# Adjacency blocks 1 to 11 loaded as 2 MB transfers with 16 KB rows, six raw slots, and a reordered VectorE and end stage

**Profiler page.** One profiled execution on the slowest core, in us unless ns is written; L12 is line 12 of the kernel. 1 busy time (PEld: TensorE's weight loads), 2 busy tenths in 40 slices (PEclk: granted clock), 3 DMA queues, 4 the chain that ended last, 5 costly groups with the idle time before them and its releaser, 6 DMA issues.

```text
span 161.3 us, 3261 instructions; the slowest of 8 cores (159.4 to 161.3 us)
## 1 busy us (share of the span) xinstructions
PE 139.8 (87%) x1175; PEld 117.9 (73%) x1175; DVE 115.4 (72%) x405; ACT 109.6 (68%) x168; POOL 26.0 (16%) x50
## 2 busy tenths in 40 slices
PE   6797839969699997699999697999998999999750
PEld 5696727847588876588888586888886888887530
DVE  0449496295839296989896989964968994338891
ACT  3007579298779956968969685999798899161130
POOL 2000200400070000053000050040003400024271
PEclk9999996999999999999999999999999999999998
DMA  4999999999999999999999999999999980000305
GB/s 101 237 311 299 343 340 302 332 363 324 328 333 350 329 344 341 333 321 353 345 299 331 285 302 347 357 318 333 369 329 347 335 309 14 4 0 0 129 7 135
DMA packets 7794, 43.88 MB, mean 272 GB/s; under 512 B 864, under 2 KB 1120, under 8 KB 3680
## 3 DMA queue, kind: packets, MB, share of 16 engines
q1 hardware_dynamic: 7776, 43.65, 82.1%
HBM read 42.60 MB, written 1.05 MB: 271 GB/s over the span
## 4 chain that ended last, share of the span: by engine, by line
PE 35%; DMA 34%; ACT 10%; DVE 9%; issue 4%; SPq 2%; POOL 2%; ACTq 0%; POOLq 0%
DMA raw<-in_adjT 34%; PE banks L763 31%; ACT mask L432 7%; ACT G L413 2%; PE banks L244 2%; DVE junk_dve L485 2%; DVE G L525 2%; DVE y L254 2%; DVE stats L259 1%; SPq L318 1%; ACT banks L423 1%; PE banks L749 1%; PE banks L229 1%; DVE Zf L602 1%; POOL e L380 1%
## 5 line engine op out<-in xcount | busy, mean ns | idle before, releaser
L763 PE MATMUL banks<-G,mask 128*128 128x257 f16 x1024 | 119.1, 275 | 7.4 <-ACT mask L432 6.5
L763 PEld LDWEIGHTS banks<-G,mask 128*128 128x128 f16 x1024 | 99.6, 98 | 24.6 <-issue 7.5
L432 ACT ACTIVATE mask<-raw,step_bias 128x1024 f16<-128x1024 int32 x62 | 67.6, 1143 | 14.8 <-DMA raw<-in_adjT 14.8
L380 POOL TENSOR_TENSOR e<-euler,above 128x4 f32<-128x4 f32 (+1 forms) x15 | 17.5, 1180 | 107.3 <-DVE above L510 107.3
L525 DVE SCALAR_TENSOR_TENSOR G<-x_all,e,G 128x256 f16<-128x256 f32 x64 | 26.7, 480 | 9.5 <-ACT G L413 9.5
L413 ACT ACTIVATE G<-x_all,e 128x256 f16<-128x256 f32 x64 | 27.2, 499 | 7.0 <-POOL e L380 4.9
L485 DVE CUSTOM_DVE_ANT_0 junk_dve<-x_all,wd 128x256 bf16<-128x256 f32 x60 | 21.7, 419 | 0.0
L533 DVE TENSOR_SCALAR banks<-banks,e 128x257 f32<-128x257 f32 x28 | 11.7, 484 | 10.1 <-PE banks L763 7.4
L552 DVE TENSOR_TENSOR xsum<-xsum,x_all 128x1024 f32<-128x1024 f32 x14 | 17.0, 1217 | 0.0
L423 ACT ACTIVATE banks<-banks,e 128x257 f32<-128x257 f32 x28 | 10.7, 439 | 1.5 <-PE banks L763 1.5
L236 ACT ACTIVATE ZT<-banks 128x256 f32<-128x256 f32 x8 | 3.1, 383 | 12.3 <-PE banks L229 11.0
(11 more groups left out here) (64 smaller groups left out, 65.8 us busy)
## 6 DMA issues: line engine op xcount, KB each, us to landing
raw<-in_adjT SPq DMA_DIRECT2D x32, 1024.0 KB, 16.8
x_all<-in_x_nodes SPq DMA_DIRECT2D x16, 512.0 KB, 17.5
out<-y SPq DMA_DIRECT2D x1, 512.0 KB, 3.0
row_consts<-in_W_b SPq DMA_DIRECT2D x1, 384.5 KB, 22.9
att_WT<-in_WT SPq DMA_DIRECT2D x1, 259.0 KB, 3.7
out<-y SPq DMA_DIRECT2D x1, 256.0 KB, 3.1
out<-y SPq DMA_DIRECT2D x2, 128.0 KB, 2.5
```

Source lines behind the costliest of these rows:

```text
L380: nc.gpsimd.tensor_tensor(e[:, cols], euler[:, 0:JT + with_factor], above[:, cols], ALU.pow).then_inc(e_set, 1)
L432: nc.scalar.activation(mask[:, n % MSK, at], raw[:, n % RAW, at], ACT.Sigmoid, bias=step_bias[:, 0:1], scale=200.0).then_inc(mask_set, 1)
L763: return nc.tensor.matmul(bank(h * IT + i)[:, 0:E1], mask[:, n % MSK, at:at + P], g_slot(b)[:, t, part, 0:E1], start=(b == 0 and t == 0 an ...
```

**Timings so far.**

| what | before |
|---|---|
| median of 3 runs | 161.94 us (161.91 to 162.76) |
| the profiled execution: its own time / its span | 163.16 us / 161.3 us |
| busy: PE, PEld, DVE, ACT, POOL | 139.8, 117.9, 115.4, 109.6, 26.0 us |
| the chain that ended last | PE 35%, DMA 34%, ACT 10%, DVE 9%, issue 4% |
| idle of ACT before masks, ended by the loads of raw | 14.8 us, 12 times |
| idle of PE ended by masks / by diag (the top's broadcast) | 6.5 us, 6 times / 5.1 us, 5 times |
| loads of raw | 32 of 1024 KB, 16.8 us from issue to landing (median) |
| DMA packets | 7794, 43.88 MB |

**Computes.**

```
H = X @ W_fc + b_fc                                  # X 8192 x 256, W_fc 256 x 256
scores = (H @ w_att[:d])[:, None] + (H @ w_att[d:])[None, :] + b_att
scores = where(A > 0, scores, -1e9)                  # A 8192 x 8192 int32
alpha = softmax(scores, axis=1)
out = layernorm(X + alpha @ H)
```

**Modification.** Four parts. Blocks 1 to 11 are read in one transfer of 2 MB each, with a 16 KB row for a partition (the layout in HBM puts a block's two halves beside each other for all blocks); blocks 0 and 12 to 15 stay in two transfers of 1 MB. There are six raw slots; a block's transfer takes two neighbouring ones and waits until both are free; both its masks wait for the one transfer. Node loads that stood between the two halves are issued ahead of the pair. On VectorE, the scores and the top of a step come ahead of the lower halves of the next block. At the end, the first half's transposes and products are put one and two steps earlier in TensorE's queue, ScalarE normalises row tiles 0 to 5 (before: 4 and 5), and VectorE does the sums of tiles 4 to 7 ahead of most of the last steps of those tiles.

```diff
-TRANSPOSE_STEP, PROJECT_STEP = 1, 3
-RAW, MSK, GR = 5, 6, 4
+TRANSPOSE_STEP, PROJECT_STEP = 0, 1
+RAW, MSK, GR = 6, 6, 4
+WHOLE_BLOCKS = range(1, 12)
...
+WHOLE = {AT[(b, 0)] for b in WHOLE_BLOCKS}
+RAW_SLOT = {n: (n - 1 if n - 1 in WHOLE else n) % RAW for n in range(1, NCH)}
...
-            return raw_in[n % RAW], 16 * (n // RAW + (n % RAW > 0))
+            return raw_in[RAW_SLOT[n]], 16 * RAW_COUNT[n]
...
-            return IT <= r < RT - 2
+            return r < RT - 2
...
             for n, (b, h) in enumerate(CHUNKS):
+                if n - 1 in WHOLE:
+                    continue
+                last_chunk = n + (n in WHOLE)
                 if n:
-                    for q in LOADED_AT[n]:
+                    for q in LOADED_AT[n] + (LOADED_AT[last_chunk] if n in WHOLE else []):
                         load_nodes(q)
-                if n == RAW:
+                if last_chunk > RAW:
+                    sp.wait_ge(*mask_made(last_chunk - RAW))
+                if n in WHOLE and n >= RAW or n == RAW:
                     sp.wait_ge(mask0_set, JT)
-                elif n > RAW:
-                    sp.wait_ge(*mask_made(n - RAW))
...
+                elif n in WHOLE:
+                    sp.dma_start(raw[:, n % RAW:n % RAW + HALVES, :].rearrange("p s w -> p (s w)"), adjT[b]).then_inc(raw_in[n % RAW], 16)
...
-                if n == NCH - 2:
-                    for r in range(2):
-                        transposed(act, fast, r)
-            for r in range(2, RT):
+            for r in range(IT):
                 transposed(act, fast, r)
+                if r == IT - 1:
+                    normalise_act(act, fast, 0)
+            normalise_act(act, fast, 1)
+            normalise_act(act, fast, 2)
             for r in range(IT, RT):
-                if on_act(r):
-                    normalise_act(act, fast, r)
+                transposed(act, fast, r)
+                if r == IT + 1:
+                    normalise_act(act, fast, IT - 1)
+            normalise_act(act, fast, IT)
+            normalise_act(act, fast, IT + 1)
...
+                for q in SCORED_IN[n]:
+                    scores(q)
+                if n in TOP_STARTS:
+                    start_top(TOP_STARTS[n])
                 if n + 1 in OPENED:
                     after = OPENED[n + 1]
                     if after in SEG_START:
                         rescale_low(segment_of(after))
                     low(after)
-                for q in SCORED_IN[n]:
-                    scores(q)
-                if n in TOP_STARTS:
-                    start_top(TOP_STARTS[n])
...
-            for r in range(IT - 1):
+            for r in range(IT):
                 end_of(dve, fast, r)
-                if r:
-                    normalise_dve(dve, fast, r - 1)
-            for r in range(IT, RT):
+            for r in range(IT, RT - 1):
                 sums(r)
                 reciprocal(dve, fast, r)
-                if r == IT:
-                    end_of(dve, fast, IT - 1)
-                    normalise_dve(dve, fast, IT - 2)
-                elif r == IT + 1:
-                    normalise_dve(dve, fast, IT - 1)
-                else:
-                    end_of(dve, fast, r - 2)
+            residual(dve, fast, IT)
+            sums(RT - 1)
+            reciprocal(dve, fast, RT - 1)
+            moments(dve, fast, IT)
+            deviation(dve, fast, IT)
+            end_of(dve, fast, IT + 1)
             end_of(dve, fast, RT - 2)
...
-                if 0 <= step - PROJECT_STEP < IT - 1:
+                if 0 <= step - PROJECT_STEP < IT:
                     project(pe, fast, step - PROJECT_STEP)
...
-                if i == 0:
-                    project(pe, fast, IT - 1)
...
-            "adjT": np.ascontiguousarray(edges.transpose(2, 0, 4, 3, 1)).reshape(NB, HALVES, P, CW),
+            "adjT": np.ascontiguousarray(edges.transpose(2, 4, 0, 3, 1)).reshape(NB, P, HALVES * CW),
```

More of the change, by code:

```diff
@@ L52 @@
 PARTS = 2
+WHOLE = {AT[(b, 0)] for b in WHOLE_BLOCKS}
+RAW_SLOT = {n: (n - 1 if n - 1 in WHOLE else n) % RAW for n in range(1, NCH)}
+RAW_COUNT = {n: sum(m not in WHOLE and m % RAW == RAW_SLOT[n] for m in range(1, n) if m - 1 not in WHOLE)
+                + sum(m % RAW == RAW_SLOT[n] for m in WHOLE if m <= n)
+                + (RAW_SLOT[n] == n % RAW and n not in WHOLE) for n in range(1, NCH)}
 WARM_UP, WARM_ON, WARM_LAST = 23, 24, 24
@@ L285, in normalise_act @@
         def normalise_act(act, f, r):
-            act.wait_ge(f.shift_set, r - IT + 1)
+            act.wait_ge(f.shift_set, r + 1)
             nc.scalar.activation(y[:, r, :], y[:, r, :], ACT.Identity, bias=shift_out[:, r:r + 1],
@@ L315, in _, with edges @@
             ahead = sp.mark_branch_hint_location()
+            def edges(b, h):
+                return adjT[b][:, h * CW:(h + 1) * CW]
             def load_nodes(q):
@@ L323, in _ @@
             for n, (b, h) in enumerate(CHUNKS):
+                if n - 1 in WHOLE:
+                    continue
+                last_chunk = n + (n in WHOLE)
                 if n:
-                    for q in LOADED_AT[n]:
+                    for q in LOADED_AT[n] + (LOADED_AT[last_chunk] if n in WHOLE else []):
                         load_nodes(q)
-                if n == RAW:
+                if last_chunk > RAW:
+                    sp.wait_ge(*mask_made(last_chunk - RAW))
+                if n in WHOLE and n >= RAW or n == RAW:
                     sp.wait_ge(mask0_set, JT)
-                elif n > RAW:
-                    sp.wait_ge(*mask_made(n - RAW))
                 if n == 0:
-                    sp.dma_start(raw[:, 0, :], adjT[b, h]).then_inc(raw0_in, 16)
+                    sp.dma_start(raw[:, 0, :], edges(b, h)).then_inc(raw0_in, 16)
                     for q in LOADED_AT[0]:
                         load_nodes(q)
+                elif n in WHOLE:
+                    sp.dma_start(raw[:, n % RAW:n % RAW + HALVES, :].rearrange("p s w -> p (s w)"), adjT[b]).then_inc(raw_in[n % RAW], 16)
                 else:
-                    sp.dma_start(raw[:, n % RAW, :], adjT[b, h]).then_inc(raw_in[n % RAW], 16)
+                    sp.dma_start(raw[:, n % RAW, :], edges(b, h)).then_inc(raw_in[n % RAW], 16)
                 if n == ROW_LOADS_AFTER:
@@ L351, in _ @@
                             sp.wait_ge(gen_raw_used, n - 1)
-                        sp.dma_start(raw[:, n % 2, :], adjT[step % NB, h]).then_inc(gen_raw_in[n % 2], 16)
+                        sp.dma_start(raw[:, n % 2, :], edges(step % NB, h)).then_inc(gen_raw_in[n % 2], 16)
                 store(sp, slow, 0, RT, gen_stored)
```

**Predicted.** Loads set the pace to about 100 us, so the end is chunk 20's arrival plus TensorE's remaining work and the last steps. +3.1 - 1.9 - 0.7 - 2.0 = -1.5 us gave 160.4 us, 8 in 10 between 157.8 and 163.2.

**Outcome.** Run time went up by 1.0%.

The changed kernel took 164.05 us (median of 6 runs, 163.78 to 164.45) beside 162.32 us of the kernel before on the same chip: a ratio of 1.0103, with an interval of 1.0069 to 1.0136. It is 1.7 us slower. All medians and ratios are of runs in the chip's fast state; one run of the changed kernel on the second chip, at 180.79 us, was not and is left out.

A forecast was written before the change was run, and what follows sets the result against it.

The forecast's parts named there:

- the first half of a block waits for the second: At block 10, chunk 20 lands only with chunk 21, so TensorE's last run begins 3.1 us later.
- a rate gain of 2%, or 1.9 us over the 94 us of loading: Loads ahead of chunk 20: longer rows estimated to raise the DMA rate 2%, saving 1.9 us.
- The 5% from which the 2% was taken: Loads: 342 GB/s in the stretch with few node loads, 326 with more, a difference of 5%.
- the wait of a broadcast that the scores' order removes: Tops of steps: with scores ahead of the lower halves, the 0.74 us wait for diag goes; -0.7 us.
- the end stage: End: VectorE loses four normalisations and the 1.03 us wait for Zf shrinks; put at 2.0 us saved.
- The sixth slot: Load issue: the sixth slot lets loads be issued earlier, which brings nothing since the queue never ran dry.
- The other side: Rows no faster, lower halves hold TensorE back: +3.1 - 2.0 = +1.1 us, 163.0 us; slower given 0.26.
- rows that move no faster: Loads, within the strongest opposing case: 16 KB rows bring no rate gain, so the 1.9 us saving is absent.
- lower halves that hold TensorE back: Steps, within the same opposing case: lower halves, now behind the scores, hold TensorE back by about a microsecond.

The follow-up runs named there:

- the edges' part alone: Kernel before with only 2 MB transfers with 16 KB rows for blocks 1 to 11, six raw slots and the HBM layout; 168.45 us, ratio 1.0207.

**Why the prediction was wrong.**

The forecast was 160.4 us, a gain of 1.5 us; measured was a loss of 1.7 us (164.05 us beside 162.32 us).

**The main cause: the first half of a block waits for the second.** That a transfer of 2 MB makes the first half's mask wait for the second megabyte was seen, and sized at 3.1 us at block 10, whose arrival was taken for the last that holds TensorE up. The size was right: in the kernel before, the second half of block 10 landed 3.05 us behind the first (medians of the cores), and in the changed kernel TensorE started that block 3.06 us later in the profile. With two transfers of 1 MB in the pair's place, and everything else of the change kept, the kernel took 0.9904 of the time before; when the masks of both halves were then made to wait for both, it took 1.0034. So that wait alone is worth 1.3%, 2.1 us. It is less than the 4.2 us by which it moved TensorE's work on block 10. Part of the difference is that with early halves TensorE waits again between 110 and 150 us, for masks and for ScalarE's copies of transposed sums, 0.9 us in the median core, where with joint masks it waits for under 0.1 us; the rest was not traced.

**The step that failed: "a rate gain of 2%, or 1.9 us over the 94 us of loading".** The rate was about right: 338 GB/s where the kernel before had 331 between 60 and 100 us, and 1.0 to 1.3% more than with 8 KB rows in the same 2 MB transfers. (The 5% from which the 2% was taken were those of one core; over all cores the two stretches ran at 331 and 337.5 GB/s.) What failed is the step from rate to arrival. A mask waits for the last of the sixteen parts of a transfer. At block 10 the middle part landed 0.9 us sooner than in the kernel before and the last one 0.3 us later, so of the 1.9 us nothing came. The cause is that with 16 KB rows the parts land further apart: between 60 and 95 us of the loading the last part came 3.1 us behind the middle one, where it had been 1.7 us. Put back to 8 KB rows with all else kept, the middle part of block 10 landed 1.2 us later, the last part 0.8 us sooner, and the kernel took 165.86 us against 166.54 us, so the rows gained nothing and may have cost 0.4%. The Trainium skill says in "DMA: Bandwidth & Descriptors", section "Why a DMA increments its semaphore by 16 and not by 1", that a transfer runs on up to 16 engines that finish independently; the landings here agree, 2.8 us from the first to the last in the kernel before and 4.0 us in the changed kernel, as means over all loads. It says in "Perfetto Trace Analysis", section "DMA Optimizations", that larger DMA sizes saturate HBM bandwidth better, with steps up to 8 KB as its example; the 1 to 2% more GB/s agree, and the time went the other way.

**Sum of the edges' part.** Forecast at +3.1 - 1.9 = +1.2 us, it measured +2.07% when it was put alone on the kernel before, 3.4 us of 164.7 us. The wait makes 1.3% of this. The transfer of 2 MB with 16 KB rows makes about 0.8%: that is what lies between the changed kernel (1.0115) and the one with joint masks and two transfers of 1 MB (1.0034). How the 0.8% divide between the size and the rows stays open.

**The other parts: direction right, size somewhat too large.** The forecast gave 2.7 us to them: 0.7 us for the wait of a broadcast that the scores' order removes, 2.0 us for the end stage. In the profiles, from the start of block 10 to the last normalisation it was 58.5 us before and 56.0 us after: 2.4 us. In the kernel's time it was less: with the edges' part alone it took 1.0207, with all parts 1.0103 and 1.0115, about 1.0% or 1.6 us. The wait for the broadcast's input did go, from 5.1 us to 0.4 us in sum, but all of it ahead of block 10 was hidden by the loads, as forecast. The end stage, from the small matmuls ahead of chunk 28 to the last normalisation, went from 28.5 us (129.84 to 158.39 us) to 27.1 us (131.89 to 159.02 us): 1.4 us, not 2.0. The forecast took VectorE for what sets the pace to the last normalisation. With its work lightened, GpSimd set it: it worked off the inverse deviations of four row tiles without a pause for the last 4.4 us, at 1.3 us for a tile, and began on them only when VectorE had done the last sum. That an earlier start would bring the missing 0.6 us is argued; no run moved it.

**What is left.** In the two profiles +3.06 - 2.43 = +0.6 us was measured where -1.5 us was forecast, and the rate's 1.9 us make nearly all of that difference. The rest of the measured 1.7 us lies between executions (the profiled one of the kernel before took 163.16 us, its median is 162.32 us), and its cause stays open. The sixth slot, put at nothing, was never changed alone.

**The rivals.** The other side had been told as rows that move no faster and lower halves that hold TensorE back. The first was nearly so in effect, by another way: the rate rose and the arrival did not. The second shows in few places: on the slowest core no matmul behind the first chunk waits for a lower half; on three other cores one does, for 1.8 to 2.6 us between 36 and 56 us, and at block 10 one core waits 0.28 us. That the pairs left a gap of 6.5 us ahead of chunk 2 did not matter: with blocks 1 to 5 back in single transfers it fell to 2.6 us and the kernel stayed at 1.0112 (1.0115 with all eleven pairs on the same chip).

**What to carry to other kernels.**

Where a stream of loads sets the pace, the size of a transfer is also the grain at which work may start: count the delay of its first half at the last place where the compute engine waits for a load, in full as an upper bound (here 2.1 of 4.2 us reached the kernel's time), and give each half a transfer and a semaphore of its own there. A higher GB/s is worth what the last part of a transfer gains in arrival, so read landings, not rates. And when one engine is taken off the path at the end, look which engine's queue of small steps comes next.

**What the runs showed of the hardware that was not expected.**

The sixteen parts of a load drift apart as the stream goes on: in the changed kernel, on its slowest core, first and last part of a load lay 0.9 us apart at the first load and over 7 us apart at the last ones; in the kernel before 1.0 and about 3 us. Between 60 and 95 us the drift goes with the length of the rows: 3.7 us with 8 KB rows and 4.9 to 5.1 us with 16 KB rows in 2 MB transfers. At the last loads this is less clean: on the second chip the kernels with 8 KB rows have 4 to 6 us there, the kernel with the edges' part alone 5 to 6 us and the changed kernel 7 us. The engines had work all the time in between (DMA share 0.99 to 1.01 on every core of these two kernels from 24 to 100 us), so an engine that was ahead must have gone on with the next transfer. Which of the engines lag, and why, no run here shows.
